# A four-layer gated cross-attention kernel: unread products in other numbers and at more places

**Trace summary.** How to read it: one execution, slowest core, us unless ns; L and a number is a source line. 1 busy time by engine, 2 the same in 40 slices (tenths; PEclk the granted TensorE clock), 3 DMA queues, 4 the chain that set the end, 5 groups by cost and what they waited for, 6 DMA issues and landing times. The chain is left out here.

```text
span 1278.1 us, 24190 instructions
## 1 busy us (share of the span) xinstructions
PE 1095.4 (86%) x8692; PEld 718.4 (56%) x8692; DVE 736.7 (58%) x2377; ACT 589.7 (46%) x1245; POOL 653.1 (51%) x1228
## 2 busy tenths in 40 slices
PE   8998554889999987999878999998998979983793
PEld 3444223357777863455535834544786747772792
DVE  6888387366454426887633368882455544545243
ACT  2788454355555443667422218876222355431231
POOL 5453373685566258664132555534133378547363
PEclk9899866999999995999858999997998989975897
DMA  4000290000000002000005499000100000001673
GB/s 139 20 2 2 42 105 1 1 1 1 1 1 1 1 1 73 2 2 2 4 24 174 127 173 125 2 2 1 48 1 1 2 1 1 2 22 51 186 225 131
DMA packets 54875, 54.21 MB, mean 42 GB/s; under 512 B 9787, under 2 KB 45905, under 8 KB 54758
## 3 DMA queue, kind: packets, MB, share of 16 engines
q1 hardware_dynamic: 49702, 44.75, 16.9%
q0 software_dynamic: 3712, 6.35, 1.5%
q10 hardware_dynamic: 1344, 1.57, 0.3%
HBM read 31.99 MB, written 21.97 MB: 42 GB/s over the span
## 5 line engine op out<-in xcount | busy, mean ns | idle before, releaser
L550 DVE TENSOR_REDUCE x_minus_max<-banks 128x2 f32<-128x512 f32 x256 | 167.6, 686 | 27.5 <-PE banks L536 25.8
L558 ACT ACTIVATE x_probs<-banks 128x512 f32<-128x512 f32 x256 | 145.3, 597 | 49.3 <-PE banks L542 47.3
L536 PE MATMUL banks<-x_kT,x_qT 32*128 32x256 bf16 x512 | 88.2, 278 | 9.5 <-DVE x_minus_max L550 5.6
L1844 DVE CUSTOM_DVE_ANT_0 x_work<-banks,hide_later_keys 128x128 f32<-128x128 f32 (+1 forms) x256 | 79.8, 352 | 27.1 <-PE banks L1957 25.4
L1888 ACT ACTIVATE x_work<-banks 128x384 f32<-128x384 f32 x128 | 62.4, 494 | 56.8 <-PE banks L1963 55.9
L542 PE MATMUL banks<-x_qT,x_kT 32*128 32x256 bf16 x512 | 85.3, 284 | 2.6 <-ACT x_probs L558 2.5
L1261 DVE TENSOR_REDUCE x_minus_max<-banks 128x2 f32<-128x512 f32 x64 | 43.2, 685 | 56.8 <-PE banks L1518 56.8
L575 PE MATMUL banks<-x_probs,x_v_with_ones 128*32 128x256 f32 x1024 | 72.8, 404 | 3.3 <-ACT x_probs L558 3.3
L536 PEld LDWEIGHTS banks<-x_kT,x_qT 32*128 32x128 bf16 x512 | 26.9, 92 | 70.9 <-DVE x_minus_max L550 36.2
L1548 PEld LDWEIGHTS banks<-x_v_with_one,x_probs 128*128 128x128 f32 x512 | 60.4, 192 | 5.6 <-issue 5.6
L3567 POOL DMA_INDIRECT f_returned_rows<-f_tile_out,f_tile_rows x46 | 45.3, 984 | 34.4 <-issue 19.0
(11 more groups left out here) (616 smaller groups left out, 3037.6 us busy)
## 6 DMA issues: line engine op xcount, KB each, us to landing
f_sorted_rows<-f_row_without_home SPq DMA_DIRECT2D x10, 845.0 KB, 20.6
w_f_moe<-in_f_experts SPq DMA_DIRECT2D x11, 578.0 KB, 4.0
f_sorted_rows<-f_row_without_home SPq DMA_DIRECT2D x5, 903.0 KB, 20.7
y_resident<-in_f_w SPq DMA_DIRECT2D x10, 384.0 KB, 3.8
f_tile_rows<-f_sorted_rows SPq DMA_DIRECT2D x23, 130.0 KB, 2.9
w_f_wg<-in_f_w SPq DMA_DIRECT2D x5, 384.0 KB, 3.7
w_f_wu<-in_f_w SPq DMA_DIRECT2D x4, 384.0 KB
w_f_wd<-in_f_w SPq DMA_DIRECT2D x4, 384.0 KB
```

The source lines that it names most:

```text
L536: mm = nc.tensor.matmul(K.PS[:, SMAX0 + m % 2, t * S:(t + 1) * S], h["qT"][r, c % 3, g, t * P:(t + 1) * P], h["kT"][r, c % 3, g, :], start ...
L550: K.nc.vector.tensor_reduce(h["nm"][:, b % 2, :, n], K.PS[:, SMAX0 + n % 2, :].rearrange("p (t n) -> p t n", t=T), AX_X, ALU.max, negate=T ...
L558: K.nc.scalar.activation(h["p"][:, n % (2 * HG)], K.PS[:, ST0 + n % 2, :], ACT.Exp).then_inc(s["p"].sem, 1)
L1844: ins = nc.vector.tensor_tensor_reduce(unused[:, m % 2, t, 0:w], K.PS[:, TOP + m % 2, t * P:t * P + w], hide[:, t, 0:w], -1.0, -HIDE, ALU. ...
```

**Timings so far.**

| | us |
|---|---|
| median of 3 runs | 1283.0 (1278.69 to 1285.43) |
| the profiled execution | 1279.93 |
| its span | 1278.1 |
| TensorE busy | 1095.4 (86%) |
| VectorE busy | 736.7 (58%) |
| GpSimd busy | 653.1 (51%) |
| ScalarE busy | 589.7 (46%) |
| mean granted clock of TensorE | 0.893 |

**Reference program.**

```python
x = x + tanh(g_xattn[0]) * L0_xattn(layernorm(x), ctx, mask)      # 16 heads of 8
x = x + tanh(g_ffn[0])   * L0_ffn(layernorm(x))                   # quantised weights and rows
x = x + tanh(g_xattn[1]) * L1_xattn(layernorm(x), ctx, ...)       # 8 heads of 64
x = x + tanh(g_ffn[1])   * L1_ffn(layernorm(x))                   # latent attention, 4 experts
x = x + tanh(g_xattn[2]) * L2_xattn(layernorm(x), ctx)            # 16 heads of 8
x = x + tanh(g_ffn[2])   * L2_ffn(layernorm(x))                   # 16 experts, 8 chosen
x = x + tanh(g_xattn[3]) * L3_xattn(ctx, layernorm(x), mask)      # perceiver, 2 heads of 64
x = x + tanh(g_ffn[3])   * L3_ffn(layernorm(x))                   # 8 experts, 2 chosen
```

**Change tried.** The unread products get other numbers and other places. HELD0 goes from 30 to 44 products: the slots (-2, 2) to (-2, 9) stay, (-2, 10) to (-2, 15) have 2 and 1 in turn, (-1, n) has 2 at even and 1 at odd n except for none at 1, 4, 7, 8 and 13, and (0, 1), (0, 2), (0, 3), (0, 5) have one each. HELD2 goes from 74 to 58: it gets the same numbers from (-2, 10) on and 2 instead of 3 at (-2, 7) and (-2, 8). The quantised layer gets 3 ahead of each L1060 group (and 3 in the first turn of the loop) and 2 ahead of each L1043 group; they use the third weight matrix and write bank MISC. In the perceiver 4 stand ahead of the wait for the exponentials of batches 5, 6 and 7, into the bank that the value products then begin to write.

```diff
-HELD0 = {(-2, 2): 3,(-2, 4): 3,(-2, 5): 3,(-2, 6): 3,(-2, 8): 3,(-2, 9): 1,(-2, 10): 1,(-2, 11): 1,(-2, 12): 1,(-2, 13): 1,(-2, 14): 1,(-2, 15): 1,(-1, 1): 1,(-1, 3): 1,(-1, 5): 1,(-1, 7): 1,(-1, 9): 1,(-1, 11): 1,(-1, 13): 1,(-1, 15): 1}
-HELD2 = {(-2, 1): 24, (-2, 4): 2, (-2, 7): 3, (-2, 8): 3, **{(-2, n): 2 for n in range(10, 16)},
-         **{(-1, n): 1 if n in (1, 4, 7, 8, 13) else 2 for n in range(1, 16)}, **{(0, n): 1 for n in range(1, 6)}}
+HELD_X3 = 4
+HELD0 = {(-2, 2): 3, (-2, 4): 3, (-2, 5): 3, (-2, 6): 3, (-2, 8): 3, (-2, 9): 1, **{(-2, n): 2 - n % 2 for n in range(10, 16)},
+         **{(-1, n): 2 - n % 2 for n in range(1, 16) if n not in (1, 4, 7, 8, 13)}, **{(0, n): 1 for n in (1, 2, 3, 5)}}
+HELD2 = {(-2, 1): 24, (-2, 4): 2, (-2, 7): 2, (-2, 8): 2, **{(-2, n): 2 - n % 2 for n in range(10, 16)},
+         **{(-1, n): 2 - n % 2 for n in range(1, 16) if n not in (1, 4, 7, 8, 13)}, **{(0, n): 1 for n in (1, 2, 3, 5)}}
...
+F0_HELD = (3, 2)
...
+                def hold(products):
+
+                    for _ in range(products):
+                        nc.tensor.matmul(K.PS[:, MISC, :], wq[:, 2, 0:P], wq[:, 2, :], start=True, stop=True)
+
...
                 for b in range(B):
+                    hold(F0_HELD[0])
                     if b >= 1:
                         turn_hidden(b - 1)
                     if b + 1 < B:
                         up(b + 1)
                     if b >= 1:
                         down(b - 1)
+                    hold(F0_HELD[1])
                     if b + 2 < B:
                         turn_rows(b + 2)
+                hold(F0_HELD[0])
                 turn_hidden(B - 1)
                 down(B - 1)
...
             if g == 0 and b >= 2:
                 pe.wait_ge(s["out_banks"].sem, s["out_banks"].after(b - 2))
+            if g == 0 and b >= B - 3:
+                pe_hold_clock_early(K, OUT0 + b % 2, HELD_X3)
             pe.wait_ge(s["p"].sem, s["p"].after(b, 2 * g + 2))
```

**Forecast.** It took the four places as bound differently: TensorE's products in the third layer's fill and perceiver, VectorE in the quantised layer and nearly in the first fill. Terms -2.65 - 0.9 - 1.9 - 2.4 = -7.9 us gave 1275.5 us, range 1267 to 1284.

**Effect.** Change in run time: -0.5%.

| | median, us | lowest to highest | ratio to the kernel before, 95% interval |
|---|---|---|---|
| before, 20 runs beside it | 1285.35 | 1271.32 to 1297.40 | |
| changed, 20 runs | 1277.39 | 1271.60 to 1294.71 | 0.995 [0.9931, 0.9969] |
| changed, run again later, 6 runs | 1274.39 | 1268.67 to 1277.03 | 0.9896 [0.9846, 0.9945] |

The ratio times 1285 us is -6.4 us, interval -8.9 to -4.0. The sum of the prediction was -7.9 and its time 1275.5. The later runs give -13.4 us, -19.8 to -7.1. Executions over 1.5% above the fastest of the same kernel are left out of the ratios, though not of the medians.

The account below looks back on a forecast made before the run.

Parts of the forecast that it names:

- Third layer's fill, -2.65: Third layer's attention fill: 16 of 74 unread products removed, most of them on the chain, saves 2.65 us.
- the bound of -1.5: Third layer's fill: the smallest saving, -1.5 us, if VectorE is late sooner.
- The sign named for it, 13.4 us: Third layer's fill: L787 of the first two batches about 13.4 us apart instead of 15.2.
- First layer's fill, -0.9: First layer's fill: 14 more products keep the clock full, net -0.9 us; +2.6 at worst if it falls.
- Its three terms, +0.6, +0.3 and -1.8: First layer's fill: products at (-2, n) cost 0.6 us, at (-1, n) 0.3; next batch gains 1.8 by full clock.
- Quantised layer, -1.9: Quantised layer: 43 products mostly covered by waits; batches -1.1, end -0.8, sum -1.9 us, bounds -2.5 and +2.7.
- The -1.1 in the batches: Quantised layer's batches: faster L921 at full clock and 0.6 us less of VectorE's waits for gates, together -1.1 us.
- The sign "above 0.9 past 176 us": Quantised layer: its clock would be above 0.9 past 176 us.
- Perceiver, -2.4: Perceiver's last batches: two groups cost 0.86 us each, clock held from 1131.56 gains 4.1; net -2.4 us.
- The first (the clock falls as before): Perceiver: clock falls despite the products, its part +1.9 us, sum -3.55, 1279.4 us; chance 0.33.
- The second (unread products hold the clock nowhere): First layer, quantised layer, perceiver: products run at half clock, +3.0 us, 1286.0, up to 1289.4; chance 0.12.
- The third (dips elsewhere shift): Whole kernel: comes out at nothing as clock dips at untouched places shift, 1282 to 1284 us; chance 0.1.

Follow-up runs that it names:

- the combined one: Changed kernel without batch 5's perceiver group, with 30 instead of 24 products at HELD2 (-2, 1) and five at third layer's (6, 4): 1275.19 us, 0.9921; again 1271.91, 0.9884.
- all but the third layer: Changed kernel with the old table HELD2 (74 products) in the third layer's fill: 1277.43 us, ratio 0.9927 to the kernel before.
- the control: The kernel before, unchanged, timed against itself: 1288.48 against 1289.13 us, ratio 1.0003.
- the late version: Kernel before plus 2 x 4 unread products in the perceiver, ahead of the value products of batches 6 and 7 only: 1287.06 us, ratio 0.9964.

**Why the prediction was right, step by step.**

The time (1277.39 for 1275.5) and the sum (-6.4 [-8.9, -4.0] for -7.9) came out as forecast. The terms did not all.

**Third layer's fill, -2.65: right in mechanism, too large.** Where the clock stayed and TensorE did not stand still, the same three stretches come out within 0.03 us in every execution. ScalarE's L733 (L735 after) marks the batches:

| | first rows to batch 1 | batch 1 | batch 2 |
|---|---|---|---|
| old table | 12.02 to 12.04 (six) | 15.19 to 15.20 (eight) | 14.17 to 14.19 (five) |
| new table | 11.59 to 11.60 (four) | 13.69 to 13.72 (five) | 14.09 to 14.10 (four) |
| forecast of the difference | -0.65 | -1.8 | -0.2 |
| measured | -0.43 | -1.5 | -0.09 |

That is -2.0. The ten products gave 1.5 instead of 1.8 because VectorE, at 12.97 of 13.71, is late sooner than I took; the measured sum lies between the -2.65 and the bound of -1.5 that was named for this. The sign named for it, 13.4 us, was 13.7. Against these 2.0 stands something not foreseen: in all five traces of kernels with the first layer's and the quantised layer's products together (the changed kernel twice, the combined one twice, all but the third layer) the sorted rows landed 2.7 to 3.1 us after ScalarE's L733, in the other eight 1.9 to 2.1. It takes back 0.7 to 1.1 us, which is why the table above shows -1.06 to -1.26 and not -2.0.

The traces point at where it comes from. The rows are fetched once GpSimd's last scatter of f_returned_rows has landed. GpSimd issues it 3.2 us ahead of L733 in all 13. In the eight it landed 1.0 us ahead of L733; in the five 0.3 us ahead to 0.1 behind, and there, and only there, a 16 KB "instruction" transfer ran beside it (from 2.3 to 2.1 us ahead of L733 on, for 0.9 to 1.3 us). The queues and this scatter's landing over the same 3.2 us, in the kernel before (730.2 to 733.4) and the changed one (730.1 to 733.3):

```profile
q0 software_dynamic: 64, 0.06, 6.5%
...
f_returned_rows<-m_tile_out,m_tile_rows POOLq DMA_INDIRECT x1, 2.2
```

```profile
q0 software_dynamic: 64, 0.06, 6.6%
q8 instruction: 1, 0.02, 2.6%
...
f_returned_rows<-m_tile_out,m_tile_rows POOLq DMA_INDIRECT x1, 3.3
```

Unread products are instructions too: with 57 more of them ahead, that transfer falls elsewhere. That it delays the scatter is what 5 of 5 against 0 of 8 say; no run moves it alone.

**First layer's fill, -0.9: right in this pair of traces (-0.77), but by a baseline that was a draw.** Its three terms, +0.6, +0.3 and -1.8, came out as +0.58, +0.12 and -1.47 (gaps of L733: 13.51, 13.19, 15.74 before, 14.09, 13.31, 14.27 after). The step that failed is one that I did not write down: that a dip in one profiled execution is the kernel's dip. It was 6.8 us long there and between 0 and 31 us in others. The only execution with the old table that kept its clock takes 13.72, 12.80 and 13.83 us, 1.3 us less than the changed kernel's first execution. So the 14 products cost about 1.3 us where they are not needed (one execution), and where they are they save up to 8.6. By the medians of the table the place is worth -3.1; its timing alone says -0.28% [-0.59, +0.02], or -3.6 us [-7.6, +0.3], which agrees with that and with nothing at all.

**Quantised layer, -1.9: the end right, the batches too large.** From VectorE's last L921 (L926 after) to its last L942 (L947) it is 8.45 us before and 7.61 after, -0.84 where I had -0.8. The -1.1 in the batches came out at +0.4 in this pair of traces: five gaps of VectorE's L921 together 28.93 before (175.16 to 204.09), 29.35 after (174.36 to 203.71). The rows of the waits from 160 to 216 us (total, times, longest), of the kernel before and of the changed one:

```profile
DVE f_hidden L921 <- ACT f_gate L1025: 3.9, 4, 2.5
...
DVE f_row_max L911 <- POOL xn L338: 0.5, 1, 0.5
```

```profile
DVE f_hidden L926 <- ACT f_gate L1030: 4.3, 5, 2.5
...
DVE f_row_max L916 <- POOL xn L338: 1.2, 2, 0.7
```

But this pair is a draw too, the trace before being the mildest of seven. In all 13 the five gaps are 28.93 to 29.93 us without the products (median 29.60) and 28.84 to 29.35 with them (29.00), and VectorE's waits for the gates 4.71 and 4.27 us (medians, all batches). So the batches gave -0.6 where I had -1.1, the end -0.84, and the place is worth -1.2 (medians +0.93 and -0.27). I had read VectorE's busy time (15.71 of 17.0) as the bound and taken the 0.6 us of its waits at half clock as TensorE's. Yet TensorE was at half clock for 61 to 68 us in this layer without the products and for 34 to 41 with them: some 22 us less of it for 1.2 us, and the timed runs of this part alone do not show it (-0.05%). VectorE, GpSimd, TensorE and ScalarE wait for each other there in turn, and TensorE's products seem to be a small part of the 5.8 to 6.2 us of a batch; that was not tested by itself. The sign "above 0.9 past 176 us" was wrong: 0.83.

**Perceiver, -2.4: right in mechanism, too small.** I called it an even bet whether products hold the clock there. They did in all eight traces with them, and none of six without had it: the clock is 1.00 between batch 6's and batch 7's value products instead of 0.50 for 13.7 us. Whatever else a kernel had changed made no difference to it, so this is the step that the runs show best. The window of that stretch in the control and in the late version:

```profile
1146.00:1160.00 14.00, 13.12 (x65) 10.32 (x64) 4.79 (x24) 3.39 (x11) 5.77 (x8) 0.51 0.06 20
```

```profile
1126.00:1147.00 21.00, 16.62 (x143) 13.65 (x143) 11.58 (x74) 7.25 (x23) 11.72 (x19) 1.00 0.09 30
```

The term was -3.16 and not -2.4, for two reasons. Batch 5's group occupies TensorE for 0.87 us (1125.54 to 1126.41) but costs 0.62 at the end (3.78 less 3.16). And GpSimd comes free sooner. Its own scatters came forward by 1.1 us, as worked out (-1.9 + 0.86). From their start to that of the next group it was 8.50 us before (1138.41 to 1146.91) and is 5.82 after: -2.7, where I had -2.2, as I had left 0.7 us between GpSimd's end and the next group, and it is 0.17. GpSimd's timeline after, from the first scatter of the one group to the first of the next:

```profile
1143.74 1.06 POOL L3565 DMA_INDIRECT f_sorted_rows<-w_f_moe,f_scatter_rows  x1 [4.54 <-DVE f_scatter_rows L3481]
...
1148.65 0.74 POOL L3028 TENSOR_TENSOR x_resident<-x_resident,w_x_bo 128x256 f32<-128x256 f32 x1
1149.56 0.98 POOL L3565 DMA_INDIRECT f_sorted_rows<-w_f_moe,f_scatter_rows  x1 [0.17 <-issue]
```

GpSimd, and no longer TensorE, is late there. Batch 5's group is not needed: without it the clock stays (the late version).

On the Trainium skill's rule (TensorE: Matmul & The Clock Gate, "Loop structure matters more than you think"), that long waits between bursts lose the clock: by it these groups could only add. This case's runs show otherwise. Waits of 1.03 to 1.05 us with nothing behind them lost the clock in each of six traces. Followed by four unread products, waits of 0.88 or 0.89 us (five traces) and of 1.02 to 1.05 us (three, without batch 5's group) kept it, so it is not the shorter wait that does it. The wait in the control, and the wait with the products behind it in the combined version's second trace:

```profile
1144.00 0.27 PE L3150 MATMUL banks<-identity_bf,x_max_rows 128*128 128x128 bf16 x2 [1.05 <-POOL x_max_rows L3011]
```

```profile
1119.11 0.27 PE L3167 MATMUL banks<-identity_bf,x_max_rows 128*128 128x128 bf16 x2 [1.05 <-POOL x_max_rows L3026]
1119.21 1.02 PE L504 MATMUL banks<-f_ones_bf 128*128 128x512 bf16 x4
```

The 131 ns that the Trainium skill's section "Back-to-back issue gap" gives for a product in a stream with weight loads does not fit either. Four took 0.86 and 0.87 us from the first start to the next group's, 0.216 each, as in the earlier trace rows, though these have their weight loads. The same section's figure for a product by itself, about 216 ns, is what they take.

**The rivals.** The first (the clock falls as before) is ruled out by eight traces. The second (unread products hold the clock nowhere) too; only its pricing of a lost first fill has its like in one execution of six. The third (dips elsewhere shift) is real, but as scatter from execution to execution: 470 to 600 us went from -0.06 to +5.27 and the tail from -8.3 to +5.6 with the code there unchanged or nearly so. I had 2 us for such a dip; they are worth up to 6. In the low end of the range, the -1.5 for the first layer at its best has no working.

**How much of it was luck.** By the medians over all the traces the four places are worth -3.1, -1.2, -1.1 (third layer, executions without a stall) and -3.2 us, -8.6 in all; the forecast had -0.9, -1.9, -2.65 and -2.4. That -7.9 comes so near is in part luck: two terms were too large by 2.3 us together and two too small by 3.0.

**What stays open.** The parts timed alone give -0.28%, -0.05%, +0.03% and, for the perceiver, +0.38% and -0.08%; the whole gives -0.5% and -1.04%. Trace and timing agree on the sum (-8.6 us is -0.67%) and not on the perceiver: -3.2 us at its place in each execution is -0.25%, and its two timings lie above that by 0.63% and 0.17%; the first interval, from +0.06%, excludes it. As its products stand behind all other places, chance in those is the likeliest cause (its two traces lost 6.8 and 7.8 us in the first fill), but that was argued, not shown. The clock recorded with every timed run gives the half clock of a whole execution, twice the missing share times the span. For the perceiver's part its median is 288 us against 293 for the kernel before beside it, only 5 less although 13.7 go at its place; in the later set it is 288 against 309. That speaks for half clock at other places in the first set, and not for its whole 1.0038. That the extra instructions move the instruction transfers for everything behind them is a rival in the same direction, and untested. For the whole change it is 224 us against 309 in the set that has both: 85 us less of half clock, for 13 us of time.

**What to carry to other kernels.**

Where a clock is granted and lost by the course of events, one profiled execution is a draw: price a dip by several executions of the kernel before, and compare places by the shift of the same instruction, which resolved 0.03 us here where 12 timed runs resolved 4. Put unread products directly behind a wait after which a long stretch of products stands on the path; there eight of them were worth 3.8 us each time. Full clock won back is not time won: where four engines wait for each other in turn, 22 us of it gave 1.2. And count unread products as instructions: they move the transfers that bring instructions in, which here went with a scatter landing 0.7 to 1.1 us late.

**What was not expected of the hardware.**

- Two executions with the same instructions 0.35 us apart for 10 us parted by the clock alone, 5.6 us in the end.
- TensorE stood still for 1.75 to 2.6 us with nothing to wait for in 3 of 13 traces, between 788 and 802 us, in the third layer's first batches. The DMA engines are full there (mean share 1.25 from 762 to 803 us in the first of the three), but they are as full in the traces without a stall. Behind each stall the clock was lost, 4.3 to 6.0 us in all.
- A wait of 4.03 or 4.04 us for which the profile shows no reason either, in the third layer's experts (976.33 in the kernel before), is in every trace. No "instruction" transfer of 16 KB landed in the 7 us before its end, so its cause is another or is not seen.
- A scatter landed 2.9 to 3.3 us after its issue instead of 2.2 in each of the five traces in which an "instruction" transfer ran beside it.
